# Row scan in two groups, chunk-contiguous results, 2 KB input and output runs, two staging buffers in mixing

**Profiler page.** One profiled execution on the slowest core, in us unless ns is written; L12 is line 12 of the kernel. 1 busy time (PEld: TensorE's weight loads), 2 busy tenths in 40 slices (PEclk: granted clock), 3 DMA queues, 4 the chain that ended last, 5 costly groups with the idle time before them and its releaser, 6 DMA issues. The chain is left out here.

```text
span 9621.5 us, 184658 instructions
## 1 busy us (share of the span) xinstructions
PE 7630.9 (79%) x67232; PEld 4008.3 (42%) x67232; DVE 6715.8 (70%) x10660; ACT 5672.1 (59%) x6624; POOL 605.1 (6%) x263
## 2 busy tenths in 40 slices
PE   5976976985996895896797697688888777777877
PEld 2242243343243233234225224466666445454544
DVE  6966966976986885895796696677776545454454
ACT  5944952962971881891792593466665444444544
POOL 0000000000000000000000000244443000000000
PEclk9988988988997997998898898899998888888988
DMA  7817836844944853962980981688886422344442
GB/s 189 211 60 225 218 85 192 222 113 156 228 120 156 219 141 128 231 168 83 247 198 36 262 211 54 195 217 217 212 215 202 143 86 103 127 149 149 141 145 84
DMA packets 1152947, 1572.51 MB, mean 163 GB/s; under 512 B 59281, under 2 KB 846993, under 8 KB 1109137
## 3 DMA queue, kind: packets, MB, share of 16 engines
q1 hardware_dynamic: 1152144, 1561.70, 58.9%
HBM read 1024.60 MB, written 536.87 MB: 162 GB/s over the span
## 5 line engine op out<-in xcount | busy, mean ns | idle before, releaser
L505 ACT ACTIVATE arena<-arena,spline_knots 128x2048 f32<-128x2048 f32 x1536 | 2970.6, 1997 | 272.7 <-DVE arena L465 272.5
L522 PE MATMUL ps<-arena,spline_weights 128*32 128x512 f32 x24576 | 2743.8, 595 | 130.9 <-ACT arena L505 130.9
L465 DVE TENSOR_SCALAR arena<-arena,spline_knots 128x2048 f32<-128x2048 f32 x1536 | 2059.8, 1343 | 330.9 <-PE ps L522 177.9
L522 PEld LDWEIGHTS ps<-arena,spline_weights 128*32 128x32 f32 x24576 | 747.2, 110 | 2046.4 <-issue 1604.1
L1026 PE MATMUL ps<-images,w_taps 128*128 128x256 f32 x4096 | 1029.2, 412 | 278.8 <-DVE images L997 234.0
L997 DVE SCALAR_TENSOR_TENSOR images<-ps,small,images 64x256 f32<-64x256 f32 x2048 | 989.4, 483 | 272.9 <-ACT images L947 214.3
L1012 POOL TENSOR_TENSOR images<-images 128x1024 f32<-128x1024 f32 x256 | 603.5, 2358 | 6764.1 <-ACT images L967 6764.1
L1026 PEld LDWEIGHTS ps<-images,w_taps 128*128 128x128 f32 x4096 | 812.0, 205 | 495.7 <-issue 270.9
L830 PE MATMUL ps<-images,wc_scaled 128*128 128x512 f32 x2048 | 955.1, 607 | 35.6 <-ACT arena L846 26.8
L593 DVE BATCH_NORM_STATS2 stats<-images 128x6 f32<-128x512 f32 x1024 | 615.4, 678 | 234.5 <-DMA images<-mid 226.6
L670 ACT ACTIVATE arena<-ps 128x512 f32<-128x512 f32 x1024 | 532.1, 604 | 292.7 <-PE ps L611 292.7
(11 more groups left out here) (114 smaller groups left out, 6875.7 us busy)
## 6 DMA issues: line engine op xcount, KB each, us to landing
arena<-turned_x SPq DMA_DIRECT2D x2048, 256.0 KB, 4.9
arena<-in_x SPq DMA_DIRECT2D x512, 256.0 KB, 5.2
turned_x<-images SPq DMA_DIRECT2D x128, 1024.0 KB, 7.4
mid<-images SPq DMA_DIRECT2D x32, 4096.0 KB, 27.5
images<-mid SPq DMA_DIRECT2D x64, 2048.0 KB, 19.2
mid<-images SPq DMA_DIRECT2D x64, 2048.0 KB, 13.3
images<-mid SPq DMA_DIRECT2D x128, 1024.0 KB, 20.5
out<-arena SPq DMA_DIRECT2D x512, 256.0 KB, 3.4
```

What stands on the lines that cost most here:

```text
L465: eng.tensor_scalar(SQ[n % 4], U4[i % 3], ktab[:, at + d:at + d + 1], ktab[:, at + 3 + d:at + 4 + d], ALU.max, ALU.min).then_inc(clamped, 1)
L505: eng.activation(SQ[n % 4], SQ[n % 4], ACT.Square, bias=ktab[:, at + 8 + d:at + 9 + d]).then_inc(squared, 1)
L522: last = eng.matmul(PS[q * C:(q + 1) * C, i % 4 * 2 + part, :], diag[:, at:at + C], SQ[n % 4][:, q * SC:(q + 1) * SC], start=(d == 0 and p ...
```

**Old kernel.**

| what | value |
|---|---|
| median of 3 runs | 9629.87 us (9628.74 to 9638.76) |
| profiled execution | 9623.15 us, span 9621.5 us |
| TensorE matmul busy | 7630.9 us (79%) |
| VectorE busy | 6715.8 us (70%) |
| ScalarE busy | 5672.1 us (59%) |
| GpSimd busy | 605.1 us (6%) |
| DMA moved | 1572.51 MB, mean 163 GB/s, 1152947 packets |
| packets under 512 B / 2 KB / 8 KB | 59281 / 846993 / 1109137 |

**Computes.**

```python
x = x + _L0_conv_ref(_gn(x), grid, W)            # spline of each value
x = x + _L1_conv_ref(_gn(x), R_real, R_imag, W, b)  # DCT along w, FFT along h, 32x32 modes mixed, plus x @ W.T
x = x + _L2_conv_ref(_gn(x), w, b)               # scan over the rows
x = x + _L3_conv_ref(_gn(x), kernel, conv_w, conv_b)  # 2D FFT, 16x16 modes mixed, plus 1x1 conv, gelu
# the scan of layer 2: each row needs the one above it
def step(carry, row):
    x = row + carry
    r = jax.nn.relu(conv_row(x) + b)   # 5 taps along w, 32 x 32 channels
    return (r, r)
_, out_rows = lax.scan(step, init, rows)
```

**Modification.**

- Loading and storing view a tile's 64K values as 128 runs of 512 values (2 KB), one for each partition, where it was four runs of 128 values for each. The order of the columns is kept by a strided view: in loading of the PSUM output of the transposes, in storing of their input.
- Storing transposes straight out of the image columns, without a VectorE copy to a staging slot. The copies from PSUM alternate between ScalarE and VectorE, over eight PSUM banks, and the loops are unrolled.
- The scan has two groups of eight images where it had four of four, so its matmuls have 512 columns where they had 256, and its merges 64x512 elements where they had 64x256. ReLU is taken for each group.
- The scan's results go to a new DRAM tensor `scanned`, in which each partition's part of a chunk (16 images by 256 values) is one run of 16 KB. Layer 3 fetches an image from it in runs of 1 KB, where it read runs of 8 KB from `mid`.
- Mixing stages the spectrum in two buffers by turns. The second one lies in the arena and is cleared by GpSimd during the normalising block before it; `WM` moves to partitions 64 to 95.

```diff
-    x_v = x.rearrange("b h w c -> (b h w c)").rearrange("(g n p f) -> g p n f", n=NT, p=P, f=P)
-    out_v = out.rearrange("b h w c -> (b h w c)").rearrange("(g n p f) -> g p n f", n=NT, p=P, f=P)
+    x_v = x.rearrange("b h w c -> (b h w c)").rearrange("(g p n f) -> g p n f", n=NT, p=P, f=P)
+    out_v = out.rearrange("b h w c -> (b h w c)").rearrange("(g p n f) -> g p n f", n=NT, p=P, f=P)
...
+    scanned = nc.dram_tensor("scanned", [H // 4, P, B, 4 * J], F32, kind="Internal").ap()
...
                             for n in range(NT):
-                                last = eng.transpose(PS[:, u, n * P:(n + 1) * P], slot[u][:, n * P:(n + 1) * P],
-                                                     ident[:, :])
+                                last = eng.transpose(PS[:, u, :].rearrange("p (f n) -> p n f", n=NT)[:, n, :],
+                                                     slot[u][:, n * P:(n + 1) * P], ident[:, :])
...
-        WM = ARENA[0:32, 8192:12288]
+        WM = ARENA[64:96, 12288:16384]
+        STAGE_B = ARENA[:, 8192:9216]
...
-                                src = mid[ds(p * 2 + e, 1), :, k * 4 * CH:(k + 1) * 4 * CH].squeeze(0)
-                                eng.dma_start(X[:, e * HW + k * 4 * CH:e * HW + (k + 1) * 4 * CH], src)\
+                                src = scanned[k * 8:(k + 1) * 8, :, ds(p * 2 + e, 1), :].rearrange(
+                                    "c p b n -> p c (b n)")
+                                dst = X[:, e * HW + k * 4 * CH:e * HW + (k + 1) * 4 * CH]
+                                eng.dma_start(dst.rearrange("p (c n) -> p c n", c=8), src)\
...
-            stage = vms[:, :].rearrange("p (n m) -> p n m", n=8)
+            stage = [t.rearrange("p (n m) -> p n m", n=8) for t in (vms[:, :], STAGE_B)]
...
-                        if i >= 1:
-                            eng.wait_ge(mixed, c0 + i)
+                        if i >= 2:
+                            eng.wait_ge(mixed, c0 + i - 1)
...
-                                    dst = stage[h * 64:(h + 1) * 64, h * 4 + slot * 2 + e, 0:4 * km]
+                                    dst = stage[i % 2][h * 64:(h + 1) * 64, h * 4 + slot * 2 + e, 0:4 * km]
...
-        G = 4
+        G = 2
...
-                        eng.dma_start(mid_rows[:, :, ds(c * RC, RC)], ROWS_IN[s]).then_inc(stored[s], 16)
+                        eng.dma_start(scanned[ds(c, 1)].squeeze(0), ROWS_IN[s]).then_inc(stored[s], 16)
...
-                                for half in range(2):
-                                    g = 2 * half + 1
+                                for g in range(G):
...
-                                    n = 2 * IPG * J
-                                    eng.activation(
-                                        ROWS_R[r % 4][:, half * n:(half + 1) * n].rearrange("p (g n) -> p g n", g=2),
-                                        PS[:, r % 2 * G + 2 * half:r % 2 * G + 2 * half + 2, 0:IPG * J], ACT.Relu,
-                                        bias=bias[2][:, :]).then_inc(relu[half], 1)
+                                    n = IPG * J
+                                    eng.activation(ROWS_R[r % 4][:, g * n:(g + 1) * n], PS[:, r % 2 * G + g, 0:n],
+                                                   ACT.Relu, bias=bias[2][:, :]).then_inc(relu[g], 1)
...
                                 for g in range(G):
                                     eng.wait_ge(rows[g], h + 1 + 8)
-                                    if g % 2 == 0:
-                                        eng.wait_ge(relu[g // 2], h + 1)
+                                    eng.wait_ge(relu[g], h + 1)
...
-        OUT_S = [ARENA[:, u * CH:(u + 1) * CH] for u in range(LS)]
-        OUT_T = [ARENA[:, (LS + u) * CH:(LS + u + 1) * CH] for u in range(LS)]
+        OUT_T = [ARENA[:, u * CH:(u + 1) * CH] for u in range(LS)]
...
+            def copy_out(eng, t, copy):
+                eng.wait_ge(turned, p * NST + t + 1)
+                eng.wait_ge(sent[t % LS], (p * (NST // LS) + t // LS + 1) * 16)
+                copy(OUT_T[t % LS], PS[:, t % 8, :]).then_inc(copied[t % 2], 1)
...
+                @block.tensor
+                def _(eng):
+                    for t in range(NST):
+                        if t >= 8:
+                            eng.wait_ge(copied[t % 2], p * (NST // 2) + t // 2 - 3)
+                        src = X[:, t * CH:(t + 1) * CH].rearrange("p (f n) -> p n f", n=NT)
+                        for n in range(NT):
+                            last = eng.transpose(PS[:, t % 8, n * P:(n + 1) * P], src[:, n, :], ident[:, :])
+                        last.then_inc(turned, 1)
+
+                @block.scalar
+                def _(eng):
+                    for t in range(0, NST, 2):
+                        copy_out(eng, t, lambda dst, src: eng.activation(dst, src, ACT.Copy))
+
                 @block.vector
                 def _(eng):
...
+                    for t in range(1, NST, 2):
+                        copy_out(eng, t, eng.tensor_copy)
```

More of the change, by code:

```diff
@@ L151, in build_program @@
                                     w2[:, tap, 0, :]))
-        CREDITS = {"in_free": 8, "rows_0": 8, "rows_1": 8, "rows_2": 8, "rows_3": 8,
[2 rows of a table removed]
+        CREDITS = {"in_free": 8, "rows_0": 8, "rows_1": 8,
[2 rows of a table added]
                    "stored_0": 16, "stored_1": 16, "stored_2": 16, "stored_3": 16,
@@ L340, in _ @@
                         fetch_weights(eng, p, layer, 0)
+                if layer in (1, 3):
+                    @block.gpsimd
+                    def _(eng):
+                        eng.memset(STAGE_B, 0.0)
                 @block.vector
@@ L751, in _ @@
                         last.then_inc(ready, 1)
-                        if i >= 1 and (i - 1) % 2 == 1:
+                        if i >= 2 and i % 2 == 0:
                             take(eng, i - 1)
@@ L770, in _ @@
                                 last = eng.matmul(PS[a * C:(a + 1) * C, u, k * 8:(k + 1) * 8], w[:, a * km + k, :],
-                                                  stage[:, :, k * 4 + a], start=True, stop=True)
+                                                  stage[u][:, :, k * 4 + a], start=True, stop=True)
                         last.then_inc(mixed, 1)
@@ L905, in scan @@
             conv = [S(f"conv_{g}") for g in range(G)]
-            relu = [S(f"relu_{half}") for half in range(2)]
+            relu = [S(f"relu_{g}") for g in range(G)]
             fetched = [S(f"rows_fetched_{s}") for s in range(4)]
@@ L940, in _, with normalise @@
                 def _(eng):
-                    def normalise(c, s, t, g):
-                        if g == 0:
+                    def normalise(c, s, t, part):
+                        if part == 0:
                             eng.wait_ge(fetched[s], (t + 1) * 16)
                             eng.wait_ge(rows[G - 1], c * RR + 4)
-                        for b in range(g * IPG, (g + 1) * IPG):
+                        for b in range(part * 4, part * 4 + 4):
                             last = eng.activation(ROWS_Z[s % 2][:, b, :], ROWS_IN[s][:, b, :], ACT.Identity,
                                                   bias=row_shift[:, b:b + 1], scale=row_scale[:, b:b + 1])
-                        if g == G - 1:
+                        if part == RR - 1:
                             last.then_inc(zr, 1)
@@ L965, in four @@
                                         eng.wait_ge(rows[g], h + 2 + 8)
-                                    n = 2 * IPG * J
-                                    eng.activation(
-                                        ROWS_R[r % 4][:, half * n:(half + 1) * n].rearrange("p (g n) -> p g n", g=2),
-                                        PS[:, r % 2 * G + 2 * half:r % 2 * G + 2 * half + 2, 0:IPG * J], ACT.Relu,
-                                        bias=bias[2][:, :]).then_inc(relu[half], 1)
-                    for g in range(G):
-                        normalise(0, 0, 0, g)
+                                    n = IPG * J
+                                    eng.activation(ROWS_R[r % 4][:, g * n:(g + 1) * n], PS[:, r % 2 * G + g, 0:n],
+                                                   ACT.Relu, bias=bias[2][:, :]).then_inc(relu[g], 1)
+                    for part in range(RR):
+                        normalise(0, 0, 0, part)
                     with eng.Fori(0, NRC // 4 - 1) as t:
@@ L1008, in _ @@
                                 h = (t * 4 + s) * RR + r
-                                for half in range(2):
-                                    eng.wait_ge(relu[half], h + 3)
+                                for g in range(G):
+                                    eng.wait_ge(relu[g], h + 3)
                                 xr = ROWS_IN[s][:, :, r * J:(r + 1) * J]
@@ L1029, in _ @@
                                     last.then_inc(conv[g], 1)
-        OUT_S = [ARENA[:, u * CH:(u + 1) * CH] for u in range(LS)]
-        OUT_T = [ARENA[:, (LS + u) * CH:(LS + u + 1) * CH] for u in range(LS)]
```

(12 more changed lines are left out.)

**Forecast.** Scan, loading and storing were taken to wait for transfers, and mixing's TensorE largely for staging. 9630 - 250 (scan) - 215 (loading, storing) - 75 (mixing) + 40 (fetch) = 9130, rounded up to 9160 us; 8 in 10 between 9010 and 9340.

**After the run.** The edit saved 3.3% of the run time.

The changed kernel takes 9312.18 us (median of 4 runs, 9308.91 to 9315.69), against 9629.31 us for the kernel before (4 runs): a ratio of 0.967, 95% interval 0.9653 to 0.9687, 317 us less. The profiled execution's span fell from 9621.5 to 9314.1 us.

A forecast was written before the change was run, and what follows sets the result against it.

The forecast's parts named there:

- 30 us of rounding: Whole kernel: the summed 9130 us was rounded up to 9160 us for gains that overlap.
- The scan, forecast at 250 us: Scan: a chunk of four rows falls from 19.7 to 15.8 us, 64 x 3.9 = 250 us less.
- the loop of store, load and normalising: Scan before the change: this loop sets the pace, with a load landing 19.2 us after its issue, behind the store.
- The estimate of 5 us for the contiguous store: Scan: the 2 MB store in 16 KB runs takes 5 us, where it had about half of 19.7 us.
- the recurrence: Scan with two groups: two merges, half a TensorE row and handshakes make 3.8 us a row, 15.3 us a chunk.
- The slower end: Scan: TensorE's clock drops to half, a row costs 5.8 us, the scan gains 225 us; total 9740 us, chance 0.04.
- Storing, forecast at 14 us a pair: Storing: 2 KB runs raise 287 GB/s to about 390 GB/s, 14 us less of 58 per pair, over eight pairs.
- Loading, forecast at 13 us a pair: Loading: with 2 KB runs the load ends on VectorE's measuring, about 13 us less per pair, over eight pairs.
- Mixing, forecast at 75 us: Mixing: a second staging buffer overlaps 159.3 us of TensorE's 257.8 us wait; about 75 us come back.
- The fetch for layer 3, forecast to cost 40 us: Layer 3's fetch: 1 KB runs lower 420 to about 290 GB/s, some 5 us per pair, 40 us in all.

**Why the prediction was right in direction and range, and its saving too large.**

The kernel was forecast to fall from 9630 to 9160 us (9010 to 9340); it fell to 9312 us, 317 us less where 470 were forecast. The main cause of the outcome is the scan, 157 us of the stages' sum, and there it is the two parts together: the contiguous store alone, with four groups, left the scan at 1248.9 us, two groups alone, with the 1 KB store, at 1250.6 us, both brought it from 1281.7 to 1124.6 us. Storing gave 115.5 us and loading 60 us beside it. The range held because it was wide: the terms for the scan, mixing and loading were too large by 93, 72 and 44 us, all in one direction, and only 30 us of rounding and a fetch that cost 25 us less than feared worked against them. The result lies 28 us inside the upper end.

**The scan, forecast at 250 us, measured at 157 us.** Right was that the loop of store, load and normalising set the pace before, though only just ahead of VectorE. With two groups kept and the 1 KB store put back, a load landed 19.1 us after its issue and a chunk of four rows took 19.2 us. The estimate of 5 us for the contiguous store was low, but the store did shorten the loop: it lands 7.6 us after its issue, where it took 13.3 us before, and the load behind it lands in 14.4 us where it took 19.2. The step that failed is the recurrence. The forecast took a row as two merges, half a row of TensorE and a hand-over, 3.8 us, and a chunk as four such rows, 15.3 us, with 0.5 us on top. The four rows are right: 32 matmuls take 14.68 us without a gap. What was left out is the start of each chunk, where VectorE waits 2.81 us for ScalarE, and TensorE then 2.35 us for VectorE's merge: 17.0 us a chunk, where 15.8 were forecast. ScalarE normalises a quarter of the next chunk in each row, and the last quarter stands in its order behind the ReLU of row 2, which needs the merge of row 3; so merge, ReLU and normalising follow one another once in every chunk. The row of the profile before had it: 214.3 us of VectorE's 272.9 us of idle time were put down to the normalising ACTIVATE. The forecast took them all for the load. With four groups and the contiguous store, when ScalarE waited only 51.3 us for the load, 191.9 us of them were still there. When the next chunk was normalised within three rows, the scan fell by 61.7 us to 1062.9 us; when only the load was issued earlier, it stayed at 1125.4 us.

**Two groups were not the price that the forecast took them for.** It said that they lengthen the recurrence. With four groups VectorE had 32 merges of 483 ns in a chunk, 16.2 us without a gap, and was the limit itself, at 19.0 us a chunk with the wait at its start. With two groups, sixteen merges of 750 ns take 12.0 us, and TensorE becomes the limit, at 14.68 us. With four groups kept, the contiguous store was worth 33 us.

**The slower end did not come.** The forecast's path to it had the two groups leave TensorE so many gaps that its clock drops to half. In 600 us of the scan TensorE's granted clock was 1.00, where it was 0.93 before; it was 0.94 with the two groups and the 1 KB store, and 0.93 with four groups and the contiguous store. TensorE's gaps shrank as the chunk did: its idle time before the scan's matmuls went from 278.8 to 211.6 us.

**Storing, forecast at 14 us a pair, measured at 14.4 us** (115.5 / 8). The rate rose from 287 to 383 GB/s with the DMA engines full in both, as estimated (390). That the length of the runs did it is read from the two traces: no run took back one part of the storing change alone, such as the copies on two engines or the unrolled loops. The Trainium skill ("DMA: Bandwidth & Descriptors", Specifications) puts the smallest transfer for full rate at 512 bytes. The trace does not agree: runs of 512 bytes moved 287 GB/s and runs of 2 KB 383 GB/s in this stage, and the measurement decides.

**Loading, forecast at 13 us a pair, measured at 7.5 us.** It was to end on VectorE's measuring. It still ends on the transfers: 340 to 353 GB/s with the DMA engines full and VectorE at 88 to 90%. A pair's 16.8 MB take about 48 us at 350 GB/s, where VectorE would need 64 x 0.69 = 44 us, and the first part still shares the DMA engines with the spill of the pair before. This too is read from the trace; no run tested it.

**Mixing, forecast at 75 us, measured at 3.5 us.** This step failed wholly. TensorE's idle time in front of the small matmuls was 257.8 us before and 256.6 us after. The second buffer does take 57.6 us of waits for VectorE away, but "issue" time, in which TensorE waits for nothing that the profile shows, grew by 56.8 us in their place: another wait lay under the first. In layer 3, the small matmuls of one pair in the timeline of the kernel after:

```profile
9146.55 1.90 PE L779 MATMUL ps<-spectrum_stage,arena 128*32 128x8 f32 x128 [8.41 <-DVE spectrum_stage L757]
9148.28 0.27 PE L779 MATMUL ps<-arena 128*32 128x8 f32 x8
9150.26 1.79 PE L779 MATMUL ps<-arena 128*32 128x8 f32 x120 [1.70 <-issue]
```

TensorE has already run eight matmuls of the second chunk from the second buffer, so it has what it waits for by semaphore, and then stands for 1.70 us. In this stretch the trace has a 16 KB packet of the instruction queue from 9147.47 to 9148.85, and the matmuls go on 1.4 us after its end. In the kernel before, the packet at this place ended at 9441.98, and the second chunk's matmuls began 1.5 us later, when the 1.61 us wait for the staging was over as well:

```profile
9443.52 1.89 PE L770 MATMUL ps<-spectrum_stage,arena 128*32 128x8 f32 x128 [1.61 <-DVE spectrum_stage L748]
```

That the pause is the arrival of instructions is read from the two traces alone; no run took it away. The Trainium skill ("Runtime: NRT & Kernel Launch", Instruction fetch mechanics) has engines refilled in 16 KB blocks of 256 instructions and calls the cost of crossing from one to the next mostly hidden. The 128 matmuls and 128 weight loads here fit such a block; if the pause is this cost, it was not hidden, with 1.70 us in front of a block whose work takes 1.8 us.

**The fetch for layer 3, forecast to cost 40 us, cost 14.7 us.** Runs of 1 KB came at 347 GB/s, where 290 were estimated, and TensorE's transforms need longer than the fetch; put back to 8 KB runs, the stage took 660.8 us again.

**What to carry to other kernels.**

Where a wait names one engine, follow that engine's own order before putting the time down to the transfer behind it: 2.8 us at every chunk's start here were ScalarE's order, and were still there when the load was issued earlier. Two limits of nearly equal length hide each other; the price of either part of a change then cannot be read by undoing the other, and 33 us plus 31 us make 157 us. A wait that is taken away in a stage of short, unrolled instructions should be compared with the stage's "issue" time first, since the next limit may already lie under it.

**What the runs showed of the hardware.**

- In mixing, blocks of 256 short TensorE instructions, 1.8 to 1.9 us of work each, came with pauses that no semaphore explains, mostly of 1.4 to 2.1 us and some of about 4 us, next to 16 KB packets of the instruction queue that took 0.9 to 1.4 us.
- A merge of 64x512 elements took 750 ns and one of 64x256 took 483 ns, so that doubling the columns saved 216 ns for each pair of small ones.
- Stores of 2 MB landed 7.6 us after their issue in runs of 16 KB and 13.2 us in runs of 1 KB; reads in runs of 1 KB came at 347 GB/s when nothing was stored beside them, but in the scan's mix with 1 KB stores the DMA engines moved only 220 GB/s at a share of 0.90.
- In some pairs of the changed kernel the inverse transform's first eight 512-column matmuls took 6.62 us, where they took 3.68 us before. The granted clock of that stretch was 0.57, most of it at the lower of its two levels (1.2 of 2.4 GHz), and 1.00 in the same stretch before. Ahead of it TensorE stood for 2.6 us, and for 2.2 us before, so the runs do not show what set the two apart. In three of the eight pairs layer 1's inverse transform, whose code is unchanged, took 108.4 to 108.5 us, in the others 105.2 to 105.4 us; before, one pair took 106.9 us and the others 105.2 to 105.4 us. These pairs account for the 8 us that the stage lost.
